# Causal mask by GpSimd's affine select, and a block solve spread over five tiles instead of four

## The edit

Both stages make the mask with GpSimd's affine select (keep where column minus partition is at least 0, else -1e30) in place of an addition; the mask tensor and its load are gone. The 31 steps of a group in the projection stage are laid over five tiles: the group opens in part 2 of the first with 2 steps, then come 7, 7, 7 and 8. GpSimd's transpose of the first solved group moves from its turn 10 to turn 11. `store_solved(0)` moves from the end of the queue's turn 11 to the start of turn 12, which is the same place in its order.

```diff
             def solve_part(n, part):
                 g, turn = divmod(n - 6, 6)
-                if not 0 <= g < 2 or turn > 3:
+                if not 0 <= g < 2 or turn > 4:
                     return
-                lo, hi = (0, 2, 5, 7, 9, 12, 15, 17, 20, 23, 25, 28, BS - 1)[3 * turn + part:3 * turn + part + 2]
+                lo, hi = (0, 0, 0, 2, 4, 7, 9, 11, 14, 16, 18, 21, 23, 26, 28, BS - 1)[3 * turn + part:3 * turn + part + 2]
+                if lo == hi:
+                    return
                 if lo == 0:
...
             for n in range(NT + LAG):
+                if n == 12:
+                    store_solved(0)
                 if 1 <= n <= NT:
...
                 if n in (5, 11):
-                    load_blocks(n // 6)
-                if n in (11, 17):
-                    store_solved(n // 6 - 1)
+                    load_blocks(n // 11)
+                if n == 17:
+                    store_solved(1)
...
             def far(n):
                 pool.wait_ge(gb_loaded[n % DECAYS], 16 * (n // DECAYS + 1))
-                nc.gpsimd.tensor_tensor(decay[n % DECAYS][:], decay[n % DECAYS][:],
-                                        mask_far[:].unsqueeze(1).broadcast_to([P, H, P]), ALU.add).then_inc(far_ready, 1)
-
-            pool.wait_ge(mask_loaded, 16)
+                nc.gpsimd.affine_select(decay[n % DECAYS][:], decay[n % DECAYS][:], [[0, H], [1, P]], ALU.is_ge, SHUT,
+                                        base=0, channel_multiplier=-1).then_inc(far_ready, 1)
...
-                if n in (10, 16):
-                    pool.wait_ge(step_done, 2 * (BS - 1) * (n // 6))
+                if n in (11, 16):
+                    pool.wait_ge(step_done, 2 * (BS - 1) * (n // 5 - 1))
...
# delta stage
-                nc.gpsimd.tensor_tensor(decay[:], gb[n % 2][:], mask_far[:].unsqueeze(1).broadcast_to([P, H, P]),
-                                        ALU.add).then_inc(far_ready, 1)
+                nc.gpsimd.affine_select(decay[:], gb[n % 2][:], [[0, H], [1, P]], ALU.is_ge, SHUT,
+                                        base=0, channel_multiplier=-1).then_inc(far_ready, 1)
```

More of the change, by code:

```diff
@@ L121, in solve_steps, with project_stage @@
         dve.tensor_tensor(upper[:, 0:i, i:BS], upper[:, 0:i, i:BS], prod, ALU.subtract).then_inc(step_done, 1)
-def project_stage(nc, a, ident, x_rows, scalars, mask_far, scratch):
+def project_stage(nc, a, ident, x_rows, scalars, scratch):
     x_all = x_rows[:, :, 0:D]
@@ L172, in project_stage @@
         x_loaded = [sem(f"x_loaded{i}") for i in range(4)]
-        ln_loaded, wg_loaded, g_loaded, mask_loaded = (
-            sem(c) for c in ("ln_loaded", "wg_loaded", "g_loaded", "mask_loaded"))
+        ln_loaded, wg_loaded, g_loaded = (sem(c) for c in ("ln_loaded", "wg_loaded", "g_loaded"))
         qkv_loaded = [sem(f"w_{c}_loaded") for c in "qkv"]
@@ L220, in _ @@
             sp.dma_start(cumul[:], a["mask_incl"]).then_inc(g_loaded, 16)
-            sp.dma_start(mask_far[:], a["mask_far"]).then_inc(mask_loaded, 16)
             sp.wait_ge(grow_ready, 1)
@@ L567, in _, with delta_stage @@
                     key_products(m)
-def delta_stage(nc, a, ident, x_rows, x1_all, scalars, mask_far, ffn_weights, scratch):
+def delta_stage(nc, a, ident, x_rows, x1_all, scalars, ffn_weights, scratch):
     qkv_dram, grow_dram, kt_dram, at32_dram, at64_dram, blocks_dram, solved_dram = (
@@ L2238, in constants @@
     c = {"ident": np.eye(P), "mask_incl": row <= colm, "mask_strict": row < colm}
-    c["mask_far"] = np.where(row <= colm, 0.0, SHUT)
     c["order"] = np.tile(np.arange(NE, 0, -1), (P, 1))
@@ L2292, in program @@
         with ExitStack() as until_ffn:
-            mask_far = keep(until_ffn, "mask_far", [P, P])
             scalars = keep(until_ffn, "scalars", [P, NT, NSC, H])
-            project_stage(nc, a, ident, x_rows, scalars, mask_far, scratch)
+            project_stage(nc, a, ident, x_rows, scalars, scratch)
             ffn_weights = {name: keep(until_ffn, f"ffn_{name}", shape) for name, shape in FFN_SHAPES.items()}
             x1_all = keep(until_ffn, "x1_all", [P, NT, D])
-            delta_stage(nc, a, ident, x_rows, x1_all, scalars, mask_far, ffn_weights, scratch)
+            delta_stage(nc, a, ident, x_rows, x1_all, scalars, ffn_weights, scratch)
             ffn_stage(nc, ident, x_rows, x1_all, ffn_weights)
```

## What the kernel has to compute

```
q = l2norm(silu(n @ Wq));  k = l2norm(silu(n @ Wk));  v = silu(n @ Wv)
beta = sigmoid(n @ Wb);    alpha = sigmoid(n @ Wa)
# for each token t of a sequence, and each of 8 heads (128 x 128 state):
kS = einsum('bhk,bhkv->bhv', k_t, S)
S = a_t * (S - b_t k_t kS) + b_t k_t v_t
o = einsum('bhk,bhkv->bhv', q_t, S)
```

## The kernel as it stood

| | |
|---|---|
| median of 3 runs | 1191.93 us (1191.86 to 1192.66) |
| profiled execution, time and span | 1190.13 us, span 1188.3 us |
| mean granted clock of TensorE | 0.938 |
| busy: TensorE matmul, VectorE, ScalarE, GpSimd | 84%, 51%, 39%, 32% of the span |
| projection stage, products and solves | about 45 to 290 us of the span |
| delta stage | about 293 to 557 us |

### Profiler output for the unedited kernel

One profiled execution on the slowest core, in us unless ns is written; L12 is line 12 of the kernel. 1 busy time (PEld: TensorE's weight loads), 2 busy tenths in 40 slices (PEclk: granted clock), 3 DMA queues, 4 the chain that ended last, 5 costly groups with the idle time before them and its releaser, 6 DMA issues. The chain is left out here.

```text
span 1188.3 us, 19375 instructions
## 1 busy us (share of the span) xinstructions
PE 999.6 (84%) x6743; PEld 786.8 (66%) x6744; DVE 610.5 (51%) x1498; ACT 461.3 (39%) x1007; POOL 379.5 (32%) x252
## 2 busy tenths in 40 slices
PE   5999889783799999999978788678797516999996
PEld 5455445442699999999967777667576413776674
DVE  4333894794386478323323333057877322555554
ACT  4677556441445455555323333232333101122221
POOL 1377458362352424424001111440411031121122
PEclk9999999887799999999999999899898757999999
DMA  5256566655996755564000000653000191110010
GB/s 184 106 199 218 191 199 215 230 166 179 299 264 176 236 165 168 178 188 130 2 1 1 0 0 0 229 209 98 1 0 1 53 315 41 32 33 30 28 33 1
DMA packets 109261, 142.52 MB, mean 120 GB/s; under 512 B 61441, under 2 KB 85252, under 8 KB 107014
## 3 DMA queue, kind: packets, MB, share of 16 engines
q1 hardware_dynamic: 107318, 137.35, 36.4%
q0 software_dynamic: 1872, 4.22, 1.0%
HBM read 91.22 MB, written 51.22 MB: 120 GB/s over the span
## 5 line engine op out<-in xcount | busy, mean ns | idle before, releaser
L513 PE MATMUL pj_p<-pj_w_qkv,pj_n_t 128*128 128x512 f32 x384 | 174.0, 604 | 1.0 <-ACT pj_act L472 1.0
L513 PEld LDWEIGHTS pj_p<-pj_w_qkv,pj_n_t 128*128 128x128 f32 x384 | 72.1, 195 | 81.0 <-issue 78.3
L472 ACT ACTIVATE pj_act<-pj_p 128x512 f32<-128x512 f32 x96 | 54.9, 594 | 88.5 <-PE pj_p L513 88.4
L1991 PE MATMUL ex_h_ps<-expert_w,ex_x_t 128*128 x184 | 84.5, 603 | 1.4 <-issue 0.9
L1095 POOL TENSOR_TENSOR dl_decay<-dl_gb,mask_far 128x1024 f32<-128x1024 f32 x16 | 37.7, 2355 | 149.5 <-DVE dl_attn_t L1025 126.6
L2010 PE MATMUL ex_y_ps<-ex_w,ex_h_t 128*128 x368 | 83.3, 379 | 2.2 <-DVE ex_h_t L2166 2.2
L2010 PEld LDWEIGHTS ex_y_ps<-ex_w,ex_h_t 128*128 128x128 f32 x368 | 68.2, 190 | 11.2 <-issue 2.9
L416 POOL TENSOR_TENSOR pj_rn<-pj_rn,pj_half 128x16 f32<-128x16 f32 x16 | 46.9, 2930 | 84.5 <-DVE pj_rn L383 84.2
L1234 ACT ACTIVATE ff_g_t<-ff_f,ffn_b 128x128 f32<-128x128 f32 x128 | 36.6, 368 | 79.9 <-PE ff_f L1197 79.9
L2166 DVE TENSOR_SCALAR ex_h_t<-ex_ht,ex_b_now 128x128 f32<-128x128 f32 x184 | 49.7, 343 | 33.1 <-PE ex_ht L2002 30.2
L1197 PEld LDWEIGHTS ff_f<-ff_h_t,ffn_W 128*128 128x128 f32 x512 | 61.0, 196 | 1.9 <-ACT ff_h_t L1227 1.1
(11 more groups left out here) (278 smaller groups left out, 2220.2 us busy)
## 6 DMA issues: line engine op xcount, KB each, us to landing
qkv_dram<-pj_act SPq DMA_DIRECT2D x16, 1536.0 KB, 7.7
pj_decay<-grow_dram SPq DMA_DIRECT2D x16, 512.0 KB, 4.7
kt_dram<-pj_k_t SPq DMA_DIRECT2D x16, 512.0 KB, 6.0
dl_q_in<-qkv_dram SPq DMA_DIRECT2D x16, 512.0 KB, 4.3
dl_gb<-grow_dram SPq DMA_DIRECT2D x16, 512.0 KB, 5.2
dl_k_t<-kt_dram SPq DMA_DIRECT2D x16, 512.0 KB, 7.0
dl_v_in<-qkv_dram SPq DMA_DIRECT2D x16, 512.0 KB, 4.3
expert_w<-in_ffn_W SPq DMA_DIRECT2D x8, 1024.0 KB, 12.2
```

The lines of the kernel that those rows point to most:

```text
L472: nc.scalar.activation(act[:, n % SLOTS, j * 512:(j + 1) * 512], proj[(6 * n + c) % 4][:], ACT.Silu).then_inc(act_ready, 1)
L513: last = nc.tensor.matmul(proj[(6 * n + c) % 4][:], n_t[:, n, k, :], w_qkv[:, k, j * 512:(j + 1) * 512], start=(k == 0), stop=(k == KD - 1))
L1991: last = nc.tensor.matmul(ps_h[i][:], x_t[:, k, :], w1[:, ds(e, 1), k, i * 512:(i + 1) * 512].rearrange("p o f -> p (o f)"), start=(k == 0 ...
```

## Forecast, written ahead of the run

VectorE was taken to bound the projection stage's solve tiles. Openings -13.5, fewer steps and clock -5, select -4, drain +5, catch-up +2 and later stalls +3 gave about -12.5 us: 1179 us, range 1166 to 1190.

## On the chip

New time over old: 0.9859, so faster.

The kernel takes 1176.5 us (median of 4 runs, 1174.49 to 1178.83) against 1192.3 us. The ratio is 0.9859, 95% interval 0.9825 to 0.9892: 13 to 21 us faster. The profiled execution took 1177.66 us, its span is 1175.9 us against 1188.3 us, and the mean granted clock of TensorE is 0.937 against 0.938.

A forecast was written before the change was run, and what follows sets the result against it.

The forecast's parts named there:

- The openings: Projection stage, first tile of each group: opening in part 2 shortens VectorE's waits, giving back some 6.5 + 7 us.
- Fewer steps in six tiles and less clock lost to idling: Projection stage, solve tiles: fewer solve steps per tile and less TensorE clock lost to idling, 5 us gained.
- What the schedule costs elsewhere: Projection stage: 5 us in the drain, 2 us of slower catch-up, 3 us of later work meeting the same stalls.
- The drain behind the last tile: End of the projection stage: the second group's fifth tile falls there, costing 4 to 5 us.
- The slower catch-up of the first group: Projection stage, first group: solving over five tiles makes catching up slower, costing about 2 us.
- later work meeting the same stalls: Work moved later by the schedule was said to meet the same stalls, costing 3 us.
- The schedule's terms: Projection stage: openings -13.5, fewer steps and clock -5, costs +5 +2 +3; together -8.5 us.
- The select: Projection stage masks: affine select at 1.99 us against the addition's 2.5 us, 0.5 us in each of eight tiles, 4 us gained.
- The delta stage: Delta stage: GpSimd already idles 118 us for attention, so little was said to move there.
- The way to the slower side: Select takes 5 us, stalls VectorE throughout: 2.5 us in eight tiles plus some delta-stage time, about 1198 us; slower 0.12.

## Afterwards

### Why the prediction was right in its time, and which terms of its sum were not

The forecast was 1179 us with a range of 1166 to 1190 us, and the kernel takes 1176.5 us.

**The main cause.** In the projection stage VectorE sets the pace of the tiles that carry the block solve, and both halves of the change take time out of VectorE there. The stage (from GpSimd's first power instruction to its first mask instruction of the delta stage) went from 252.5 to 237.3 us, 15.2 us less; the medians differ by 15.8 us, and the two profiled executions by 12.5 us, since 2.6 us were lost again behind the delta stage. With the new schedule alone and the mask tensor kept the stage took 244.5 us, 8.1 us less than before; adding the affine select took the other 7.1 us. So each half of the change brings about half of the gain, and neither makes it alone: the schedule alone ran in 1187.0 us and the select alone in 1184.8 us, against 1193.6 us for the kernel before beside them.

**The openings, said to give back 6.5 + 7 us.** This term was right. A tile is timed here from one run of GpSimd's power instruction, which comes once a tile, to the next. With the schedule alone, the first group's opening tile went from 19.15 to 12.96 us and the second's from 22.68 to 12.93 us. What is left of the wait for the stores, 2.3 us, stands in the tile behind the second opening (17.67 us against 15.39 us in the first group). That makes 13.7 us against 13.5. But a wait removed from an engine that bounds the stage is only worth what the engine can do in its place. With the opening moved alone, each group still solved in four tiles, the next tiles grew from 15.6 us to 19.9 and 21.8 us, since the steps that had filled the opening tile now stood before the next row sums. The stage gained only 3.4 us for 21.5 us less waiting for transfers (13.7 + 10.1 us before, 2.3 us left). Five tiles without the late opening gave 2.0 us, both together 8.1 us: the late opening frees the time and the fifth tile is what can use it.

**Fewer steps in six tiles and less clock lost to idling, said to give 5 us: the step of the schedule's sum that failed.** With the schedule alone the three tiles behind the opening took 47.76 us where they had taken 48.01 us, and the three of the second group, its wait taken off, 47.75 us where they had taken 48.00 us: 0.5 us in all. Two of each three hold 7 steps where they held 8, but wider ones (192 to 256 columns, where the old ones went down to 112), and they took 32.4 us both times. The clock did become steadier: TensorE's mean granted clock from the power of tile 0 to that of tile 15 was 0.96 before and 0.99 with the schedule alone. That brought these tiles nothing, since VectorE sets their pace.

**What the schedule costs elsewhere, said to be 5 + 2 + 3 us.** The drain behind the last tile, forecast at 4 to 5 us, grew by 3.1 us up to the issue of the delta stage's first load (25.43 us became 28.55 us). With the select in both kernels it was 3.1 us too (24.70 us became 27.79 us). With the schedule alone VectorE's last product started 17.0 us after the last power instead of 11.4 us, and the last store was issued 23.8 us after it instead of 20.7 us: the queue of stores had been the later of the two and took up part of the 5.6 us. The slower catch-up of the first group, forecast at 2 us, cost 3.1 us (from the power of tile 9 to that of tile 11 it took 26.26 us, where it had taken 23.18 us). For the 3 us of later work meeting the same stalls nothing is left over. The schedule's terms come to -8.5 us in the forecast and to -8.0 us in the trace. That is luck: 4.5 us that fewer steps and a steadier clock did not give stand against about 4 us of costs (1.9 in the drain and 3 of later stalls, less 1.1 of catch-up) that did not come.

**The select, said to give 4 us: the term that was mis-sized.** I priced it by GpSimd's copy of the same size, 1.99 us, which is 0.5 us under the addition. It takes 1.09 us by itself and up to 1.28 us beside a stalled instruction, and VectorE's instruction beside it takes 1.19 us instead of 2.45 us. That is 1.26 to 1.30 us in each of the six tiles after the openings when the select is put in alone, and 7.1 us of the stage on top of the schedule. The 7.1 us are 8.9 us in seven tiles and 0.7 us in the drain, less 1.7 us in one tile where TensorE's granted clock was 0.50 for 3 us, and 0.8 us ahead of the solve. With the schedule's -8.0 us this term, and not the openings, is why the stage gained more than the 12.5 us of the sum. The mechanism, that the stall of VectorE and not GpSimd's work is what counts, was named in the forecast and held: a power of about 1.1 us put ahead of each select, beside which VectorE's steps kept 0.42 us, lengthened no tile by more than 0.05 us, while a second select made right after the first cost 0.7 to 0.9 us in each of six tiles and nothing in the one where it fell beside a copy out of PSUM. The Trainium skill has a rule for this in "SBUF — State Buffer", section "Who interferes with whom": a VectorE instruction with two inputs in SBUF contends with a GpSimd instruction that reads SBUF, and one with at most one input there, outside the two-port modes, does not. The trace agrees with its first half by the 1.19 and 2.45 us, and with its second by the copy of the keys out of PSUM, which kept 1.28 us beside a select. It differs for the power: that reads SBUF as well, and beside it the two-input steps kept their 0.42 us. The measurement decides.

**The delta stage, said to move little.** From its first attention product to its last it kept its length to 0.3 us, with GpSimd 20 us less busy in its masks.

**The way to the slower side.** The forecast's case for a slower kernel was a select of 5 us that stalls VectorE throughout. It takes 1.1 to 1.3 us.

### What to carry to other kernels

Where VectorE bounds a stage, price a GpSimd instruction by what it adds to the VectorE instruction beside it, not by its own length: the difference of the stalled and the bare duration in the timeline is what a tile gains or loses, as long as VectorE is the bound. Look which VectorE instruction it falls beside; the copy out of PSUM paid nothing here. And when a wait is taken away from the engine that sets the pace, ask where the work goes that used to run around it: here the removed wait needed one more tile to spread over before most of it became time.

### What the runs showed of the hardware that I had not expected

- GpSimd's affine select on 128x1024 values of 4 bytes took 1.09 us with nothing beside it and up to 1.28 us beside a stalled VectorE instruction, about half of a tensor addition (2.36 us alone, 2.5 us beside one) and well under a strided copy of that size (1.98 us).
- Not every GpSimd instruction stalls VectorE's two-input instructions while it runs. Beside a power on 16 columns (2.9 us) and one on 4 columns (1.18 us) they kept 0.42 us; beside the multiply, the addition and the select one took 3.7, 2.4 and 1.2 us.
- More work on GpSimd made the kernel faster. A power of about 1.1 us ahead of each select moved the select, in six of the seven tiles that carry solve steps behind an opening, beside a VectorE instruction that reads PSUM, and the kernel went to 1171.7 us, a ratio of 0.9797 (0.9772 to 0.9822) to the kernel before, against 0.9859 (0.9825 to 0.9892) without it. Those six were 0.75 to 0.80 us shorter each, 4.6 us in all. In the seventh the select still fell beside a two-input step (1.14 us for 0.32 us bare), and that tile gained nothing. Another 1.7 us of the 6.0 us in the stage is not the select's: without the power TensorE's granted clock was 0.50 from 179 to 182 us in one tile, and with it that stretch is missing. Whether the shorter tiles prevented it is not shown, and moving the select without the power was not tried.
